# A six-pass graph network on one core: column sums by accumulated transposes, TensorE's and the fourth pass's new orders, first pass's norms by one wide square and row sums on VectorE

### What does this kernel compute?

```python
def _L0_gnn_ref(x, edge_index, Wl, bl, Wr, br):
    tgt, nbr = edge_index[0], edge_index[1]
    agg_sum = jax.ops.segment_sum(x[nbr], tgt, num_segments=n)
    deg = jax.ops.segment_sum(jnp.ones((edge_index.shape[1],), x.dtype), tgt, num_segments=n)
    agg = agg_sum / jnp.maximum(deg, 1.0)[:, None]
    out = jax.nn.relu(x @ Wl + bl + agg @ Wr + br)
    norm = jnp.linalg.norm(out, axis=1, keepdims=True) + 1e-06
    return out / norm
...
    msg = messages + jnp.mean(nodes, axis=0)          # second network: the column sums
...
def _pairnorm_pn(x):                                  # fourth network
    norm = jnp.sqrt(jnp.sum(x * x, axis=1, keepdims=True)) + EPS
    return x / norm
...
    x = _layernorm(x + _L0_gnn_ref(x, edge_index, ...), axis=-1)
    x = _layernorm(x + _L1_gnn_ref(x, ...), axis=-1)
    x = _layernorm(x + _L2_gnn_ref(x, ...), axis=-1)
    x = _layernorm(x + _L3_gnn_ref(x, ...), axis=-1)  # three convolutions: CV1, CV2, CV3
```

### What does the change do?

Column sums of L0: in place of a matrix product of each result slice with a column of 1/N, the slices are transposed and accumulated in one 128x128 region of a PSUM bank, and VectorE sums its rows once and multiplies by 1/N when L1 begins. TensorE's order in all passes but L1: turn, then column sums, then multiply (before: multiply, column sums, turn). L0's norms: ScalarE squares a block in one instruction of 512 columns into a buffer, VectorE sums the rows of the squares (`norm_sum`), and ScalarE takes the root two steps later than before; ScalarE also makes three slices of the result and VectorE one (before two and two). CV1: GpSimd raises to the power before it fetches; CV1 and CV2: VectorE adds the residual ahead of the last slices, and in CV1 ahead of `unscale_own`. Left out below: the new stage's name in the table and the removal of the constant `inv_n`.

```diff
@@ -695,9 +692,11 @@
 
             def dense(ph):
                 def step(k):
+                    j = k.back(LEAD + 4)
+                    if ph == CV1 and j.exists():
+                        power(ph, j)
                     fetch(ph, k)
-                    j = k.back(LEAD + 4)
-                    if ph in (CV1, CV2) and j.exists():
+                    if ph == CV2 and j.exists():
                         power(ph, j)
 
                 steps(pool, step, LEAD + FINAL[ph] + DEPTH)
...
@@ -890,23 +889,23 @@
             def column_sums(k):
 
                 after_result(pe, L0, k)
-                w = inv_n[:, 1:2] if k.last() else inv_n[:, 0:1]
+                n = lanes(k)
                 for a in range(A):
-                    last = nc.tensor.matmul(bank[1][:, 0:1], sub(result_of(L0, k), a), w,
+                    last = nc.tensor.matmul(bank[1][:, 0:n], sub(result_of(L0, k)[0:n, :], a), ident[0:n, 0:n],
                                             start=isinstance(k.b, int) and k.b == 0 and a == 0, stop=True,
-                                            skip_group_check=True)
+                                            is_transpose=True, skip_group_check=True)
                 last.then_inc(stage["summed"], 1)
 
             def dense(ph):
                 def step(k):
                     if k.exists():
                         sum_edges(ph, k)
+                    if k.back(1).exists():
+                        turn(ph, k.back(1))
+                    if ph == L0 and k.back(8).exists():
+                        column_sums(k.back(8))
                     if k.back(2).exists():
                         multiply(ph, k.back(2))
-                    if ph == L0 and k.back(8).exists():
-                        column_sums(k.back(8))
-                    if k.back(1).exists():
-                        turn(ph, k.back(1))
 
                 steps(pe, step, FINAL[ph] + DEPTH)
 
...
@@ -1079,14 +1078,18 @@
                     after(act, "residual", ph, k.back(S))
                     nc.scalar.activation(r[:, k.s3, :], rows[:, :], ACT.Relu).then_inc(stage["relued"], 1)
                     after(act, "relued", ph, k)
-                    rows = r[:, k.s3, :]
+                    after(act, "norm_sum", ph, k.back(R))
+                    nc.scalar.activation(extra[:, k.slot, :], r[:, k.s3, :], ACT.Square).then_inc(stage["squared"], 1)
+                    return
                 for a in range(A):
                     last = nc.scalar.activation(junk_sq[:, k.two, a, :], sub(rows, a), ACT.Square,
                                                 accum_out=pow_in[:, k.slot, a:a + 1])
                 last.then_inc(stage["squared"], 1)
-                if ph == L0:
-                    after(act, "squared", ph, k)
-                    nc.scalar.activation(root_n[:, k.slot, :], pow_in[:, k.slot, 0:A], ACT.Sqrt).then_inc(stage["norm_root"], 1)
+
+            def norm_root(k):
+
+                after(act, "norm_sum", L0, k)
+                nc.scalar.activation(root_n[:, k.slot, :], pow_in[:, k.slot, 0:A], ACT.Sqrt).then_inc(stage["norm_root"], 1)
 
             def deviation(ph, k):
 
...
@@ -1094,7 +1097,7 @@
                 nc.scalar.activation(sigma[:, k.slot, :], mv[:, k.slot, :, 1], ACT.Sqrt, bias=eps_ln[:, 0:1]
                                      ).then_inc(stage["deviation"], 1)
 
-            ON_ACT = {L0: (2, 3), L2: (2, 3), CV3: (0, 1, 2, 3)}
+            ON_ACT = {L0: (1, 2, 3), L2: (2, 3), CV3: (0, 1, 2, 3)}
 
             def finish(ph, k):
 
...
@@ -1122,6 +1125,8 @@
                 def step(k):
                     if ph in NORMED and k.back(FINAL[ph]).exists():
                         deviation(ph, k.back(FINAL[ph]))
+                    if ph == L0 and k.back(5).exists():
+                        norm_root(k.back(5))
                     if k.exists():
                         scale_sum(ph, k)
                     if ph in (L0, CV1, CV2) and k.back(3).exists():
...
@@ -1555,6 +1560,12 @@
 
                 return pow_out[:, room_of(ph, k, part), part * A:(part + 1) * A]
 
+            def norm_sum(k):
+
+                after(dve, "squared", L0, k)
+                V.reduce_sum(pow_in[:, k.slot, 0:A], extra[:, k.slot, :].rearrange("p (a d) -> p a d", d=D), AX.X
+                             ).then_inc(stage["norm_sum"], 1)
+
             def norm_eps(ph, k):
                 if ph == L0:
                     after(dve, "norm_root", ph, k)
...
@@ -1623,7 +1634,7 @@
                     after(dve, "summed", ph, k.back(R))
 
                 after_stores(dve, ph, k.back(span(ph)))
-                for a in range(2 if ph in (L0, L2) else A):
+                for a in range({L0: 1, L2: 2}.get(ph, A)):
                     if ph in NORMED:
                         if ph == L1:
                             rs_ = rstd(ph, k)[:, a:a + 1]
...
@@ -1643,6 +1654,8 @@
                         add_own(L0, k.back(1))
                     if k.back(-1).exists():
                         match(L0, k.back(-1))
+                    if k.back(4).exists():
+                        norm_sum(k.back(4))
                     if early.exists():
                         norm_eps(L0, early)
                     if late.exists():
...
@@ -1703,14 +1716,13 @@
                         match(ph, k.back(-1))
                     if k.back(5).exists():
                         norm_eps(ph, k.back(5))
+                    if k.back(5).exists():
+                        norm_inv(ph, k.back(5))
+                        residual_scaled(ph, k.back(5))
                     if ph == CV1 and k.exists():
                         unscale_own(k)
-                    if k.back(5).exists():
-                        norm_inv(ph, k.back(5))
                     if k.back(7).exists():
                         finish(ph, k.back(7))
-                    if k.back(5).exists():
-                        residual_scaled(ph, k.back(5))
 
                 steps(dve, step, FINAL[ph] + DEPTH)
 
...
@@ -1780,7 +1792,8 @@
             for ph in range(PHASES):
                 if ph == L1:
                     dve.wait_ge(stage["summed"], NB)
-                    V.tensor_copy(mean_col[:, :], bank[1][:, 0:1]).then_inc(s_mean, 1)
+                    link(V.reduce_sum(mean_col[:, :], bank[1][:, 0:P], AX.X))
+                    V.tensor_scalar(mean_col[:, :], mean_col[:, :], 1.0 / N, None, ALU.mult).then_inc(s_mean, 1)
                 spill(ph)
                 if ph == L1:
                     dve.wait_ge(s_gate_mm, 1)
```

More of the change, by code:

```diff
@@ L63 @@
     "powered": (L1, CV1, CV2),
+    "norm_sum": (L0,),
     "norm_root": (L0,),
@@ L150, in build @@
         ones_b = sb("ones_b", [P, P], BF16)
-        inv_n = sb("inv_n", [P, 2])
         powers = sb("powers", [P, 3, A])
@@ L551, in _ @@
             pool.memset(steps_to[:, 0:3, :], 0.0)
-            pool.memset(inv_n[:, :], 1.0 / N)
             pool.memset(eps_ln[:, :], LN_EPS)
@@ L563, in _ @@
                                pattern=[[-1, P]], channel_multiplier=1)
-            pool.affine_select(out=inv_n[:, 1:2], in_=inv_n[:, 1:2], compare_op=ALU.is_ge, fill=0.0, base=TAIL_P - 1,
-                               pattern=[[0, 1]], channel_multiplier=-1)
             pool.affine_select(out=before_h[:, :], in_=ones_b[:, :], compare_op=ALU.is_ge, fill=0.0, base=-1,
```

### Where does the old version spend its time?

One profiled execution on the slowest core, in us unless ns is written; L12 is line 12 of the kernel. 1 busy time (PEld: TensorE's weight loads), 2 busy tenths in 40 slices (PEclk: granted clock), 3 DMA queues, 4 the chain that ended last, 5 costly groups with the idle time before them and its releaser, 6 DMA issues.

```text
span 4118.2 us, 102803 instructions
## 1 busy us (share of the span) xinstructions
PE 3247.2 (79%) x21790; PEld 2583.2 (63%) x21790; DVE 3610.1 (88%) x14851; ACT 2852.6 (69%) x9197; POOL 2418.2 (59%) x2623
## 2 busy tenths in 40 slices
PE   7659669999798888888886699977776578867776
PEld 2224359999665555555553588876666567756665
DVE  8988868888669999999999588878888789979998
ACT  8669759999655555555554477766666577757777
POOL 5000043444178888888886544428888688865552
PEclk9879879999899999999998899999999899989999
DMA  9400145555322222222220466647777689978886
GB/s 361 164 1 0 10 122 167 166 168 167 116 75 82 84 83 81 81 81 81 81 81 33 151 198 197 196 150 243 250 252 255 221 278 295 295 230 284 275 276 218
DMA packets 369034, 673.98 MB, mean 164 GB/s; under 512 B 66028, under 2 KB 70118, under 8 KB 368754
## 3 DMA queue, kind: packets, MB, share of 16 engines
q1 hardware_dynamic: 329746, 593.07, 43.2%
q0 software_dynamic: 39008, 78.21, 7.7%
HBM read 438.49 MB, written 232.57 MB: 163 GB/s over the span
## 4 chain that ended last, share of the span: by engine, by line
DVE 35%; PE 29%; issue 18%; POOL 8%; ACT 5%; DMA 3%; DVEq 2%; ACTq 0%; POOLq 0%; SPq 0%
DVE bn L1530 5%; PE bank L886 5%; POOL rows_in L665 5%; DVE arena L1632 5%; PE bank L884 4%; DVE arena L1522 3%; ACT arena L1072 3%; PE bank L764 3%; POOL pow_out L686 3%; DVE arena L1512 3%; PE bank L863 2%; PE bank L866 2%; DVE arena L1747 2%; PE bank L858 2%; DVE arena L1611 2%
## 5 line engine op out<-in xcount | busy, mean ns | idle before, releaser
L665 POOL DMA_INDIRECT rows_in<-y,idx_now x588 | 636.1, 1082 | 181.5 <-issue 95.8
L1063 ACT ACTIVATE arena<-bank,scale_all 128x128 f32<-128x128 f32 x1960 | 556.0, 370 | 200.4 <-PE bank L847 194.9
L847 PE MATMUL bank<-rows_in,arena 128*128 128x128 f32 x3920 | 546.6, 284 | 132.1 <-DMA rows_in<-y,idx_now 99.3
L847 PEld LDWEIGHTS bank<-rows_in,arena 128*128 128x128 f32 x3920 | 495.2, 198 | 152.9 <-issue 151.5
L686 POOL TENSOR_TENSOR pow_out<-pow_in,powers 128x4 f32<-128x4 f32 (+1 forms) x296 | 431.8, 1459 | 158.6 <-DVE pow_in L1546 118.6
L886 PE MATMUL bank<-straight,arena 128*128 128x128 f32 x3136 | 469.8, 278 | 0.0
L665 POOL DMA_INDIRECT rows_in<-x,idx_now x392 | 395.3, 1008 | 124.7 <-issue 80.7
L886 PEld LDWEIGHTS bank<-straight,arena 128*128 128x128 f32 x3136 | 438.3, 196 | 9.9
L1530 DVE BATCH_NORM_STATS2 bn<-arena 128x6 f32<-128x128 f32 x1960 | 424.1, 277 | 22.1 <-ACT arena L1114 11.5
L1512 DVE TENSOR_SCALAR arena<-iota_f,key_f 128x256 f32<-128x256 f16 x1176 | 367.1, 354 | 64.6 <-DMA spill_even<-over_sum,over_to 32.7
L863 PE MATMUL bank<-ident,arena 128*128 128x128 f32 x1960 | 306.6, 280 | 146.2 <-DVE arena L1522 146.2
(11 more groups left out here) (316 smaller groups left out, 9398.1 us busy)
## 6 DMA issues: line engine op xcount, KB each, us to landing
arena<-y SPq DMA_DIRECT2D x388, 256.0 KB
arena<-spill_even SPq DMA_DIRECT2D x294, 256.0 KB
arena<-spill_odd SPq DMA_DIRECT2D x294, 256.0 KB
y<-arena SPq DMA_DIRECT2D x291, 256.0 KB
x<-arena SPq DMA_DIRECT2D x194, 256.0 KB
arena<-x SPq DMA_DIRECT2D x194, 256.0 KB
spill_even<-arena SPq DMA_DIRECT2D x1, 25344.0 KB, 71.6
spill_odd<-arena SPq DMA_DIRECT2D x1, 25344.0 KB, 138.1
```

Of the source, the lines that this page charges most:

```text
L665: pool.indirect_dma_start(rows_in[:, k.slot, t, :], None, SOURCE[ph], bass.IndirectOffsetOnAxis(ap=idx_now[:, k.slot, t:t + 1], axis=0)).t ...
L847: last = nc.tensor.matmul(sub(sum_bank(ph, k), a), hot_of(k, a // 2)[:, a % 2 * P:(a % 2 + 1) * P], rows_in[:, k.slot, a // 2, :], start=T ...
L1063: last = nc.scalar.activation(sub(u[:, k.s3, :], a), sub(sum_bank(ph, k), a), ACT.Copy, scale=scale_col(SCALE[ph][0], k, a))
```

### What were the times without the change?

| what | value |
|---|---|
| time, median of 3 runs (range) | 4122.1 us (4112.38 to 4126.75) |
| the profiled execution's own time, its span | 4119.91 us, 4118.2 us |
| mean granted TensorE clock | 0.936 |
| busy of the span: TensorE, its weight loads | 79%, 63% |
| VectorE, ScalarE, GpSimd | 88%, 69%, 59% |
| blocks in a pass, passes | 98, 6 |

### What happened to the run time?

New time over old: 1.009, so slower.

The changed kernel takes 4158.61 us (median of 4 runs, 4154.71 to 4164.94) against 4123.91 us for the kernel before in the same set of runs: a ratio of 1.009, 95% interval 1.0076 to 1.0105. It is slower by about 35 us, where 57 us of gain were forecast. The profiled execution has a span of 4153.0 us, with a mean granted clock of 0.924.

A forecast was written before the change was run, and what follows sets the result against it. TensorE was taken to bound the first layer, the limit then moving to VectorE, which also bounds the last two; no engine was full in the fourth. Gains 18 + 25 + 12 + 2 = 57 us gave 4065 us, between 4015 and 4110.

The forecast's parts named there:

- the last two layers: Fifth and last pass (CV2, CV3): limited by VectorE, so they gain nothing to speak of, 2 us.
- First pass: L0: cheaper column sums and earlier transposes move the limit from TensorE to VectorE, 5.3 to 5.4 us a block; 18 us gained.
- Third pass: L2: TensorE's new order alone removes the multiply's wait for ScalarE's copy, 0.28 us a block, some 25 us gained.
- Fourth pass: CV1: no engine full; residual sums ahead of the result free product banks earlier, at most 30 us, 12 taken.
- The way to the other side: Early transposes wait for VectorE's sums in every layer; first and fourth lose 0.3 us a block; about 4160 us; slower 0.06.

### Why was the prediction wrong?

The forecast was 4065 us, between 4015 and 4110, from four gains: 18 us in the first pass, 25 in the third, 12 in the fourth and 2 in the last two. The time was 4158.6 us, slower than before and outside the range.

**The main cause.** The change moved VectorE's loop for the fifth pass (CV2) by two instructions, to a place where its code is fetched anew at every turn: 42 packets of instructions came in 320 us, where 9 had. VectorE then stops twice every 8 blocks, for 3.90 and 2.16 us in one such turn, and the pass takes 469.5 us in place of 423.9. With 16 idle VectorE instructions put ahead of that pass, and nothing else changed, the pass took 409.5 us and the kernel 4093.7 us, 65 us less and faster than before (ratio 0.9938). The other way round, 2 idle instructions put ahead of that pass in the kernel before took it from 4118.0 to 4185.7 us.

**The whole account.** Moving all VectorE loops by 76 instructions, so that only the second pass is fetched anew, brought the changed kernel to 4017.7 us and the kernel before to 4153.8. So with the code placed alike the change is worth 136 us. Against that, fetching anew costs the changed kernel (as it stands less moved, by passes) 44.4 us in the first, 30.3 in the fourth and 58.7 in the fifth. The kernel before also has fetches in its first and fourth pass, and moving them away gains nothing: 1.3 us in the first pass, while its fourth takes 475.0 us as it stands and 510.1 moved. So 100 of the 136 us are gained against the kernel before as it stands.

**The step that failed: "the last two layers are limited by VectorE and gain nothing to speak of: 2 us".** The limit was read rightly (VectorE busy 95.4 of 100 us in the fifth pass and 95.5 in the last), and without the fetches the fifth pass did gain 12 us. But in a pass that is full on one engine a stop of that engine has nothing to hide in, and the forecast did not reckon with the place of the code at all. Such stops were visible before: VectorE had 24.8 us of waits without a releaser in 300 us of the first pass, 7 of one and 7 of another, and 38.8 us in 400 us of the fourth, one pair or one stop each 8 blocks, with 57 and 55 instruction packets in these passes where the third, fifth and last had 9 each. That an edit would bring them to the fifth could be known only from the count of VectorE's instructions.

**First pass: the mechanism was right and its slack was not reckoned.** It was said that the limit moves from TensorE to VectorE, at 5.3 to 5.4 us a block, for 18 us. The sum was also off in itself: from 5.45 us a block that leaves 0.05 to 0.15 us, 5 to 15 us over 98 blocks, and not the 0.1 to 0.25 that were written. Without the fetches the limit did move: VectorE was busy 96.8% of the time and the pass fell by 37.4 us, twice the 18 us: 468 instructions in 100 us are, at 24 a block, 19.5 blocks of 5.13 us, 4.96 of them busy where 5.15 had been put. But the stops of about 3.5 us each 8 blocks, which had lain in time that VectorE had to spare (TensorE set 5.45 us a block and VectorE had 4.75 us of work, so 5.6 us in 8 blocks), became part of the limit, and the pass took 584.0 us, 5.7 more than before. That it is not TensorE's new order was shown by putting TensorE's old order back in this pass: 588.3 us, no gain. That it is VectorE's added work is argued from its busy time; no run took the row sums alone away. In the changed kernel this pass has two stops a turn, of 2.3 and about 1.8 us, here in VectorE's timeline:

```profile
805.04 0.88 DVE L1527 SCALAR_TENSOR_TENSOR arena<-arena,own_s 128x128 f32<-128x128 f32 x3 [2.30 <-ACT arena L1062]
807.67 0.35 DVE L1527 SCALAR_TENSOR_TENSOR arena<-arena,own_s 128x128 f32<-128x128 f32 x1 [1.75 <-issue]
```

The profile puts the first down to ScalarE's scaling, but the block that VectorE takes up at 805.04 us had been scaled by 799.77; it belongs to the stop too. TensorE's granted clock is 0.50 from 806.45 us, within the second of these stops, to 813.27, and 1.00 before and behind that; from 700 to 1000 us there are seven such stretches of 3.41 or 6.83 us, one a turn. TensorE's timeline of the changed kernel in this pass:

```profile
start us, us, engine line op out<-in xcount [idle before <-releaser]
...
802.53 1.06 PE L846 MATMUL bank<-rows_in,arena 128*128 128x128 f32 x8
808.27 1.09 PE L857 MATMUL bank<-ident,arena 128*128 128x128 f32 x4 [4.68 <-DVE arena L1527]
809.15 1.06 PE L862 MATMUL bank<-ident,arena 128*128 128x128 f32 x4
810.00 1.06 PE L865 MATMUL bank<-ident,arena 128*128 128x128 f32 x4
...
815.36 0.60 PE L857 MATMUL bank<-ident,arena 128*128 128x128 f32 x4
815.80 0.38 PE L862 MATMUL bank<-ident,arena 128*128 128x128 f32 x2
```

Behind the idle 4.68 us, four transposes start 0.85 to 0.88 us after the four ahead of them; further on, at a granted clock of 1.00, it is 0.44 us (815.36 to 815.80). The granted clock of 700 to 1000 us is 0.94, where it was 1.00.

**Third pass: right mechanism, too small.** The wait of the multiply for ScalarE's copy was put at 0.28 us a block, 25 us; the pass fell by 44.7 us. The wait had been sized rightly: it stood at 18.6 us for 64 blocks in 300 us (and in the first pass at 16.3 us for 54), and the changed kernel has none. TensorE does 881 weight loads where it did 797 in 100 us, at 37 a block 23.8 blocks for 21.5, so 0.44 us a block were gained. The rest is TensorE's busy time of a block, which fell from 4.36 to 4.17 us; why it fell, no run shows.

**Fourth pass: right sign for the work, wrong engine.** Twelve us were expected from product banks that come free earlier, in a pass in which no engine was held to be full. With the loops moved the change gave 40.4 us there, and GpSimd's power ahead of its gathers alone gave 62.7 (510.1 to 447.4). The forecast did not speak of that order. What it did count on, the residual sums moved ahead, cost about 22 us together with TensorE's new order (447.4 to 469.7). As the kernels stand, the pass lost 25 us. That no engine was full was also misread: in the kernel before, from 2850 to 3150 us, VectorE was busy 267.2 us and stood in the stops for 29.4, which is 99% of the time; its missing share was the fetch and not slack. Nor is 95% a bound for VectorE: with the loops moved and the power first it was busy 293.80 of these 300 us, and in the second pass of the kernel before 298.88 of 300.

**The way to the other side** was put at 4160 us, and that the time came so close is luck. It was to be TensorE waiting for VectorE's sums in every pass; but the third pass, with the same new order, gained most, and the fifth, which lost most, lost it to the fetches.

### What carries over to other kernels?

Where an engine's wait has no releaser and comes back once a turn of a loop, count the instruction packets a turn before anything is said of the work: an edit elsewhere in the engine's program moves every loop behind it, and here two instructions were worth 67 us. Compare two versions with their loops placed alike too, for instance with idle instructions at the start of the engine's program. A change judged without that can be thrown away (here 1.009), while with such instructions it is 2.5% faster than the kernel before as it stands and 3.3% faster than that kernel with them. Placing alike is for comparing; it does not make every kernel faster (the kernel before went from 4118.0 to 4153.8 us). And a stop costs little while its engine has slack (in the first pass 1.3 us in the kernel before, 44.4 us in the changed one, where VectorE's slack was gone): whoever moves work onto such an engine pays for the work and for the stops that the slack hid.

### What did the runs show of the hardware?

The positions and the fetches fit one rule. Let VectorE's code be in pieces of 128 instructions, the first piece edge lying 71 or 72 instructions ahead of the first one counted: a loop whose body touches four or more pieces is fetched anew at each turn, one that touches three is not. This sorts all 48 cases (six passes, eight kernels; two of the kernels have their loops where another has them, so 36 differ) rightly; no other offset, no other number of pieces from 1 to 8, and no pieces of 64, 256 or 512 instructions does. CV2's body of 271 instructions began at place 112 or 113 of a piece before and at 114 or 115 after, and 114 is the first place from which 271 instructions reach a fourth piece. L1's body of 400 touches four wherever it stands. The rule was formed from the first two kernels; the others were placed by it, and all came out as it says. The 21 loops that are fetched anew have 5.1 to 5.3 packets a turn, the other 27 at most 0.22. It is a rule of what was counted here; what lies behind it was not seen.

Fetching anew is not yet a stop. In the kernel before, the next instruction of VectorE that does no work on data (an address or a register) starts 2.7 to 5.0 us behind the loop's branch where the loop is fetched anew, and 0.2 to 0.3 us where it is not (the last turn, which does not jump back, left out). What VectorE still has to do at the branch hides part of that: 1.1 us in L0 and 0.95 in CV1, but about 2.9 in L1, whose last instructions are long:

```profile
1548.84 2.87 DVE L1632 TENSOR_SCALAR arena<-arena,pow_out,nb 128x128 f32<-128x128 f32 x4
1551.63 0.16 DVE L1546 TENSOR_SCALAR pow_in<-mv 128x4 f32<-128x4 f32 x1
```

The branch ends at 1549.1 us and the next such instruction starts at 1551.98. So L1 is fetched anew at each turn (46 packets from 1366 to 2187 us), VectorE is its limit (busy 298.88 of 300 us, from 1400 to 1700), and it has no stop at all. Whether long instructions put last in the other loops would hide their stops was not tried.

Where the packets start fits pieces of 128 instructions as well. In L0 the last three of a turn are 127 instructions apart in the median, as shown above. In L1 it is less exact: in the kernel before the last three start 62, 193 or 194 and 333 to 337 instructions behind the branch. In the changed kernel, all loops moved by 76 instructions, they start at 111, 242 to 245 and 382 to 384, so about 49 later, where the edges of pieces of 128 lie about 52 later.

In the moved kernels the body of CV1, 301 instructions, touches three pieces and has 0.1 to 0.2 packets a turn, and that of CV3, 303 instructions in three pieces, has none from one turn to the next in any kernel. A second instruction queue (q8) has packets of 16,384 bytes; it carried 4 of them from 3280 to 3600 us both before and after, so it has no part in the stops.

What one turn costs also depends on the kernel: in CV2 the fetches cost 58.7 us in the changed kernel and 68.0 us in the kernel before (490.8 less 422.8), in CV1 of the kernel before less than nothing, as the slow pattern of the old order comes up without the stops.
